# Factorization machine: x as the standing operand, V streaming, and the last rows converted in the DMA

### What does this kernel compute?

```python
# x: (1024, 50000) int32 of 0 and 1; V: (50000, 64) float32; bias: (50000, 1)
xf = x.astype(V.dtype)
xv = xf @ V
sum_sq = jnp.sum(xv * xv, axis=-1)
sq_sum = xf @ jnp.sum(V * V, axis=-1)
second_order = 0.5 * (sum_sq - sq_sum)
linear = g_bias + xf @ bias
return linear + second_order[:, None]
```

### What does the change do?

The tiles of x become the weights (8 loads of 128 batch columns a tile), and the three parts of V with their c column (3 x 66 = 198 columns) stream. The batch then lies in the partitions of the sums, two blocks of 198 columns in each of four banks. V comes and is split two chunks ahead, after the second check of a chunk. In the last three chunks each chunk comes in four transfers. The last 7 tiles are brought by GpSimd with six transfers that convert int32 to bf16 on the way, started when the second-last transfer of the last chunk has landed; they go straight to TensorE and to the check. The end sums the parts in the free dimension, squares on ScalarE and reduces on VectorE. The path for wide x is one loop with buffers of its own.

```diff
+AHEAD = 2
+PIECES = [(0, 2, P, 0, BATCH), (2, 2, P, 0, BATCH), (4, 1, P, 0, BATCH), (JOINED, 1, P, 0, BATCH),
+          (JOINED + 1, 1, LAST_ROWS, 0, BANK), (JOINED + 1, 1, LAST_ROWS, BANK, BATCH)]
+HALF_PIECE = [4, 5]
-WCOLS = 2 * P
+PART = F + 2
+WCOLS = NPARTS * PART
...
+        def piece_bf(i):
+            t, n, rows, lo, hi = PIECES[i]
+            return x_tail[0:rows, t * BATCH + lo:(t + n - 1) * BATCH + hi]
...
-            for s in range(SLOTS - 1):
-                reload_row(BODIES - 1, s)
...
+            for s in range(SLOTS):
+                c = CHUNKS - SLOTS + s
+                sp.wait_ge(x_checked, (c - SLOTS + 1) * SUBS)
+                for k in range(SUBS):
+                    with_v = k == SUBS - 1 and c + AHEAD <= CHUNKS
+                    words = slice(k * CHUNK * BATCH, ROW_WORDS if with_v else (k + 1) * CHUNK * BATCH)
+                    sp.dma_start(row_in[s][:, words], x_main[c, :, words]).then_inc(last_sub_landed[s * SUBS + k], 16)
...
+        @block.gpsimd
+        def _(pool):
+            pool.wait_ge(last_sub_landed[BODY_SUBS - 2], 16)
+            for i, (t, n, rows, lo, hi) in enumerate(PIECES):
...
+                pool.dma_start(piece_bf(i), src).then_inc(piece_landed[i], 16)
...
+            for h in range(HALVES):
+                act.wait_ge(half_summed, h + 1)
+                nc.scalar.copy(half_banks(hi_sb, h), half_part(h, 0)).then_inc(hi_copied, 1)
             act.wait_ge(g_landed, 16)
...
+            for h in range(HALVES):
+                act.wait_ge(xv_ready, h + 1)
+                nc.scalar.activation(half_of(xv_sq, h), half_of(xv, h)[:, :, 0:F], ACT.Square).then_inc(squared, 1)
+                nc.scalar.activation(linear[:, h * HCOLS:(h + 1) * HCOLS], half_of(xv, h)[:, :, F],
+                                     ACT.Identity, bias=g_sb[:, :]).then_inc(linear_ready, 1)
...
+            def prepare_ahead(body, s, first, last):
+                c = body * SLOTS + s
+                if last and s == SLOTS - 1:
+                    return
+                if last and s == SLOTS - AHEAD:
+                    split(v_part(s, TAIL), w_bf_tail, TAIL, tail_prep_step, 0, w_tail_ready)
+                    return
...
+                if not first or s >= 1:
+                    dve.wait_ge(step_summed, c * SUBS)
+                split(v_part(s, GROUP), w_bf[(s + AHEAD) % SLOTS], GROUP, prep_step, (c + AHEAD) * PREP_STEPS, w_ready)
...
+                        check(body, s * SUBS + k)
+                        if k == (SUBS - 1 if last else 1):
+                            prepare_ahead(body, s, first, last)
...
+            for i in range(HALF_PIECE[0] - 1):
+                checks = check_piece(i, BATCH, checks)
+            dve.wait_ge(piece_checked, checks)
+            fold(BANK)
+            dve.wait_ge(top_folded, 2)
+            for i in range(HALF_PIECE[0] - 1, len(PIECES)):
+                checks = check_piece(i, BANK, checks)
+            dve.wait_ge(piece_checked, checks)
+            nc.vector.tensor_reduce(top_of_row[:, :], top_bits[:, 0:BANK], AX_X, ALU.max).then_inc(top_folded, 1)
...
+            for h in range(HALVES):
+                dve.wait_ge(half_summed, h + 1)
+                dve.wait_ge(hi_copied, h + 1)
+                nc.vector.tensor_tensor(half_banks(hi_mid, h), half_part(h, 1), half_banks(hi_sb, h), ALU.add).then_inc(mid_added, 1)
+                dve.wait_ge(mid_added, h + 1)
+                nc.vector.tensor_tensor(half_banks(xv, h), half_part(h, 2), half_banks(hi_mid, h), ALU.add).then_inc(xv_ready, 1)
             dve.wait_ge(wide_counted, 1)
             nc.vector.tensor_copy(wide_count[:, :], count_ps[0:1, 0:1]).then_inc(flag_ready, 1)
+            for h in range(HALVES):
+                cols = slice(h * HCOLS, (h + 1) * HCOLS)
+                dve.wait_ge(squared, h + 1)
+                nc.vector.reduce_sum(sum_sq[:, cols], half_of(xv_sq, h), AX_X).then_inc(squares_summed, 1)
+                dve.wait_ge(squares_summed, h + 1)
+                dve.wait_ge(linear_ready, h + 1)
+                nc.vector.scalar_tensor_tensor(y_sb[:, cols], sum_sq[:, cols], 0.5, linear[:, cols],
+                                               ALU.mult, ALU.add).then_inc(y_ready, 1)
...
+            def block_of(q):
+                return acc[:, q // 2, q % 2 * WCOLS:(q % 2 + 1) * WCOLS]
...
+            def multiply_tile(x, w, blocks, first=False):
...
+                for n, q in enumerate(blocks):
+                    mm = nc.tensor.matmul(block_of(q), x[:, n * P:(n + 1) * P], w, start=first and q % 2 == 0,
+                                          stop=False, skip_group_check=True)
                 return mm
```

More of the change, by code:

```diff
@@ L21 @@
 COLS = BATCH // P
+HCOLS = COLS // HALVES
 GROUP = 8
@@ L35 @@
 LAST_ROWS = VOCAB - (TILES - 1) * P
-assert CHUNKS % SLOTS == 0 and BODY_SUBS % RING == 0
+assert CHUNKS % SLOTS == 0 and BODY_SUBS % RING == 0 and HALVES == 2
 X_WORDS = GROUP * BATCH
@@ L42, with fm_kernel @@
 PITCH = -(-ROW_WORDS // 64) * 64
[L45 to L53, removed]
-WCOLS = 2 * P
-C_AT = 3 * F
+JOINED = TAIL - 2
+JOINED_ROWS = JOINED * P
+PIECES = [(0, 2, P, 0, BATCH), (2, 2, P, 0, BATCH), (4, 1, P, 0, BATCH), (JOINED, 1, P, 0, BATCH),
+          (JOINED + 1, 1, LAST_ROWS, 0, BANK), (JOINED + 1, 1, LAST_ROWS, BANK, BATCH)]
+HALF_PIECE = [4, 5]
+assert TAIL * BATCH <= X_WORDS
 NPARTS = 3
+PART = F + 2
+WCOLS = NPARTS * PART
 PREP_STEPS = 10
 BF16_256 = 0x4380
-def fm_kernel(nc, x_main, x_tail, x_last, v_start, g_bias, out):
+def fm_kernel(nc, x_main, x_joined, x_ends, v_all, g_bias, out):
     with ExitStack() as ctx:
@@ L126, in fm_kernel @@
         flag_ready = sem("flag_ready")
-        wide_row_landed = [sem(f"wide_row_landed{s}") for s in range(SLOTS)]
-        wide_piece_landed = [sem(f"wide_piece_landed{i}") for i in range(len(PIECES))]
+        wide_x_landed = sem("wide_x_landed")
+        wide_v_landed = sem("wide_v_landed")
         wide_x_converted = sem("wide_x_converted")
@@ L148, in v_part, with half_part, half_of, half_banks @@
             return row_in[s][:, X_WORDS:X_WORDS + n * VB].bitcast(F32)
-        def piece_in(i):
-            _, _, n, rows = PIECES[i]
-            return row_in[0][0:rows, PIECE_AT[i]:PIECE_AT[i] + n * BANK]
+        def piece_bf(i):
+            t, n, rows, lo, hi = PIECES[i]
+            return x_tail[0:rows, t * BATCH + lo:(t + n - 1) * BATCH + hi]
+        def half_part(h, q):
+            banks = acc[:, h * 2:h * 2 + 2, 0:2 * WCOLS].rearrange("p k (b w) -> p k b w", w=WCOLS)
+            return banks[:, :, :, q * PART:q * PART + VB]
+        def half_of(t, h):
+            return t[:, h * HCOLS:(h + 1) * HCOLS, :]
+        def half_banks(t, h):
+            return half_of(t, h).rearrange("p (k b) w -> p k b w", b=2)
         block = ctx.enter_context(nc.Block())
@@ L157, in _, with load_row @@
         def _(sp):
[L158 to L169, removed]
+            def load_row(c, s):
+                sp.dma_start(row_in[s][:, :], x_main[c, :, 0:ROW_WORDS]).then_inc(row_landed[s], 16)
             def reload_row(body, s):
                 sp.wait_ge(x_checked, (body - 1) * BODY_SUBS + (s + 1) * SUBS)
-                load_row(row_landed, body * SLOTS + s, s)
+                load_row(body * SLOTS + s, s)
+            sp.dma_start(v_first[:, :].rearrange("p (c w) -> p c w", w=V_WORDS),
+                         v_all[0:AHEAD, :, :].rearrange("c p w -> p c w")).then_inc(v_first_landed, 16)
+            for s in range(SLOTS):
+                load_row(s, s)
+            sp.dma_start(g_sb[:, :], g_bias[:, :]).then_inc(g_landed, 16)
             with sp.Fori(1, BODIES - 1) as body:
@@ L196, in _, with load_wide @@
             with sp.If(wide > 0):
[L197 to L206, removed]
+                def load_wide(c):
+                    sp.dma_start(row_in[0][:, 0:X_WORDS], x_main[c, :, 0:X_WORDS]).then_inc(wide_x_landed, 16)
+                    sp.dma_start(v_wide[:, :], v_all[c, :, :]).then_inc(wide_v_landed, 16)
+                load_wide(0)
+                with sp.Fori(1, CHUNKS) as c:
+                    sp.wait_ge(wide_chunk_summed, c)
+                    load_wide(c)
+                sp.wait_ge(wide_chunk_summed, CHUNKS)
+                at = JOINED * BATCH
+                sp.dma_start(row_in[0][:, 0:at], x_joined[:, :]).then_inc(wide_x_landed, 16)
+                sp.dma_start(row_in[0][:, at:at + BATCH], x_ends[0:P, :]).then_inc(wide_x_landed, 16)
+                sp.dma_start(row_in[0][0:LAST_ROWS, at + BATCH:at + 2 * BATCH], x_ends[P:P + LAST_ROWS, :]).then_inc(wide_x_landed, 16)
+                sp.dma_start(v_wide[:, :], v_all[CHUNKS, :, :]).then_inc(wide_v_landed, 16)
                 sp.wait_ge(wide_y_ready, 1)
@@ L210, in _, with convert @@
             sp.wait_ge(y_stored, 16)
+        @block.gpsimd
+        def _(pool):
+            pool.wait_ge(last_sub_landed[BODY_SUBS - 2], 16)
+            for i, (t, n, rows, lo, hi) in enumerate(PIECES):
+                if t < JOINED:
```

(203 more changed lines are left out.)

120 lines of the change are left out of this document (48 added, 72 removed).

### What does the profiler show before the change?

How to read it: one execution, slowest core, us unless ns; L and a number is a source line. 1 busy time by engine, 2 the same in 40 slices (tenths; PEclk the granted TensorE clock), 3 DMA queues, 4 the chain that set the end, 5 groups by cost and what they waited for, 6 DMA issues and landing times.

```text
span 527.6 us, 5830 instructions
## 1 busy us (share of the span) xinstructions
PE 383.8 (73%) x1549; PEld 151.8 (29%) x1581; DVE 437.5 (83%) x757; ACT 361.1 (68%) x206; POOL 0.2 (0%) x4
## 2 busy tenths in 40 slices
PE   0677766876877778678768777786796677577792
PEld 0223322332323323223323323232232222222332
DVE  6687787887888788888878887887888788888895
ACT  0776667767775776677577667767775776677791
POOL 0000000000000000000000000000000000000000
PEclk9998999889889889899898898898889999999996
DMA  8999999999999999999999999999999999999950
GB/s 358 447 402 447 432 425 431 444 433 423 428 441 441 423 428 431 441 433 423 431 444 436 423 428 439 433 433 425 428 444 436 423 428 439 441 425 427 403 205 2
DMA packets 8982, 217.93 MB, mean 413 GB/s; under 512 B 1264, under 2 KB 1264, under 8 KB 2448
## 3 DMA queue, kind: packets, MB, share of 16 engines
q1 hardware_dynamic: 8976, 217.85, 96.4%
HBM read 217.85 MB, written 0.00 MB: 413 GB/s over the span
## 4 chain that ended last, share of the span: by engine, by line
DMA 61%; DVE 20%; issue 10%; ACT 6%; PE 1%; DVEq 0%; SPq 0%; ACTq 0%
DMA row_in<-x_main 61%; DVE top_bits L308 13%; ACT x_bf L224 6%; DVE w_bf L281 1%; DVE v_rest L284 1%; DVE v_sum L286 1%; DVE w_bf L299 1%; DVE c_rest L297 1%; DVE w_bf L288 1%; DVE v_sq L282 1%; DVE w_bf L295 1%; ACT x_bf L237 1%; DVE c_full L290 0%; PE y_ps L428 0%; SPq L159 0%
## 5 line engine op out<-in xcount | busy, mean ns | idle before, releaser
L224 ACT CAST x_bf<-row_in 128x2048 bf16<-128x2048 int32 x192 | 350.3, 1895 | 153.3 <-DMA row_in<-x_main 150.2
L422 PE MATMUL acc_hm<-x_bf,w_bf 128*128 128x512 bf16 x752 | 244.1, 407 | 132.3 <-ACT x_bf L224 130.7
L308 DVE TENSOR_TENSOR top_bits<-top_bits,x_bf 128x2048 uint16<-128x2048 uint16 (+1 forms) x200 | 240.2, 1201 | 78.1 <-ACT x_bf L224 67.5
L422 PE MATMUL acc_lc<-x_bf,w_bf 128*128 128x512 bf16 x753 | 239.9, 400 | 0.8
L422 PEld LDWEIGHTS acc_hm<-x_bf,w_bf 128*128 128x128 bf16 x768 | 67.3, 102 | 257.5 <-ACT x_bf L224 168.3
L422 PEld LDWEIGHTS acc_lc<-x_bf,w_bf 128*128 128x128 bf16 x768 | 79.2, 103 | 103.0 <-issue 21.7
L293 DVE TENSOR_TENSOR w_bf<-v_rest,w_bf 128x512 bf16<-128x512 f32 x48 | 33.2, 693 | 0.0
L286 DVE TENSOR_REDUCE v_sum<-v_sq 128x8 f32<-128x512 f32 (+1 forms) x49 | 33.1, 676 | 0.0
L282 DVE TENSOR_TENSOR v_sq<-row_in 128x512 f32<-128x512 f32 (+1 forms) x48 | 32.8, 683 | 0.0
L284 DVE TENSOR_TENSOR v_rest<-row_in,w_bf 128x512 f32<-128x512 f32 x47 | 32.1, 684 | 0.0
L288 DVE CAST w_bf<-v_rest 128x512 bf16<-128x512 f32 x48 | 20.0, 416 | 0.0
(11 more groups left out here) (37 smaller groups left out, 25.6 us busy)
## 6 DMA issues: line engine op xcount, KB each, us to landing
row_in<-x_main SPq DMA_DIRECT2D x47, 4356.0 KB, 19.7
row_in<-x_main SPq DMA_DIRECT2D x4, 1024.0 KB, 15.3
row_in<-x_tail SPq DMA_DIRECT2D x6, 512.0 KB, 17.6
row_in<-x_last SPq DMA_DIRECT2D x2, 160.0 KB, 16.9
v_first<-v_start SPq DMA_DIRECT2D x1, 260.0 KB, 2.8
row_in<-x_main SPq DMA_DIRECT2D x1, 260.0 KB, 10.2
g_sb<-g_bias SPq DMA_DIRECT2D x1, 0.5 KB, 32.8
out<-y_sb SPq DMA_DIRECT2D x1, 4.0 KB, 1.4
```

Source lines behind the costliest of these rows:

```text
L224: nc.scalar.copy(x_bf[at % RING][:, :], x_sub(s, k)).then_inc(x_converted, 1)
L308: nc.vector.tensor_tensor(top, top, x_bf[at % RING][0:rows, 0:width].bitcast(U16), ALU.max).then_inc(x_checked, 1)
L422: mm = nc.tensor.matmul(acc[h][:, :], cols, x_bf[at % RING][:, x_at:x_at + BANK], start=start, stop=False)
```

### How long did it take before?

| | |
|---|---|
| time, median of 3 | 530.25 us (530.08 to 530.47) |
| profiled execution | 529.69 us, its span 527.6 us |
| TensorE matmul busy | 383.8 us (73%) |
| VectorE busy | 437.5 us (83%) |
| ScalarE busy | 361.1 us (68%) |
| HBM read | 217.85 MB, 413 GB/s over the span |
| ScalarE idle for x to land (L224) | 150.2 us |
| check of 2 tiles (L308), VectorE | 200 of 1201 ns |
| chain that ended last | DMA row_in 61%, VectorE 20% |

### What was predicted before the run?

The DMA was to bound the middle at 10.3 us a chunk. At the end, pieces landing at 510 to 514, plus 4.7 and 4.55 us, gave 519 to 523; with 2.6 us, 522 to 526. Predicted 523.5 us, between 519.0 and 529.0.

### Did it help?

Change in run time: -1.5%.

The kernel after takes 522.03 us (521.68 to 522.44) against 530.16 us for the kernel before on the same chip: ratio 0.9847, 95% interval 0.983 to 0.9864, or 8.1 us less. The profiled execution took 522.44 us, its span 520.5 us; that of the kernel before took 529.69 us with a span of 527.6 us, so the two traces differ by 7.1 us and not by the 8.1 us of the medians.

A forecast was written before the change was run, and what follows sets the result against it.

The forecast's parts named there:

- The middle gives nothing, since the DMA sets the pace: Between 60 and 450 us: DMA always busy at 433 GB/s, 10.3 us a chunk, same bytes moved, so no gain.
- TensorE needs 6.4 us a chunk, by the 0.10 us load as a floor: Middle: 64 matmuls of 198 columns a chunk, each counted at the visible 0.10 us weight load, 6.4 us instead of 6.9.
- VectorE works 10 us a chunk: Middle: VectorE keeps 4 checks of 1.2 us and one split of about 5 us, 10 us a chunk.
- The end is where the gain is, from the last checks and splits queued on VectorE: End: 19.6 us run on after the DMA; the last chunk loses its split, pieces need no ScalarE, 1.85 us weighing goes.
- The pieces land at 510 to 514 us, and the output follows the last one after 4.7 us: End: pieces land 2 to 6 us later than before; check, maximum, flag, additions, reductions and gaps then take 4.7 us.
- 4.55 us for the store: End: from the output value to the end of the span, 4.55 us for the store, both before and after.
- The 2.6 us added from span to time: After the span: 2.6 us between span and time, turning 519 to 523 us into 522 to 526.
- The way to a slower end, converting transfers at half the rate: End: 3.3 MB at 215 GB/s takes 15.4 us, pieces land at 520, time about 532 us; slower given 0.09.

### Why was the prediction right, and where its sum was not?

The main cause of the 8.1 us is that VectorE finishes the checks of the last chunks 4.5 us earlier (fold of the running maximum at 506.38 instead of 510.91 us). It does so because the last three chunks come in four transfers each, so that ScalarE and VectorE work on them while they land, together with V split two chunks ahead, which takes a split out of the last chunk. These two alone, put on the old kernel, took 525.84 us, 4.7 us less. With the third- and second-last chunk loaded whole again the change lost 3.8 us and the fold went to 509.70; with V one ahead again, four parts kept, it lost 2.5 us and the fold went to 508.40. With both taken back (and the last rows converted by ScalarE) the kernel took 527.55 us and the fold went to 511.63. So by the folds the two add up, in single executions: the loads in four are worth 3.2 to 3.3 us and V two ahead 1.9 to 2.0, with or without the other. The remaining parts of the span's 7.1 us are 1.6 us for a shorter way from the fold to the output and 0.9 us behind the output.

The forecast came true at its place, the end, and by its direction. That 522.03 us lies so close to 523.5 is luck: the sum followed the landing of the last pieces, which doesn't set the end, and its errors cancel (points 5 and 6).

1. "The middle gives nothing, since the DMA sets the pace": right. 433 and 432 GB/s between 60 and 450 us; the conversions of successive chunks start 10.32 us apart in both kernels.

2. "TensorE needs 6.4 us a chunk, by the 0.10 us load as a floor": the term was off, harmlessly. On the fully granted clock 16 matmuls of 198 columns take 1.54 us, of which the first's own 0.25 is latency: (1.54 - 0.25) / 15 = 0.086 us each, under the 0.097 us of a load, since loads overlap too. But the granted clock was 0.87 over the middle where the kernel before had 0.93, and a chunk kept the array busy 7.28 us in a stretch at 0.83. All of it is under 10.32 us. The Trainium skill, "TensorE: Matmul & The Clock Gate", section "Back-to-back issue gap", gives N / 2.4 + 2.5 ns as the gap of an isolated matmul on the fast clock, by which an estimate for 198 columns is 85 ns. The trace's 86 ns agrees, though here the matmuls run in a stream with a load ahead of each, for which the section calls this formula too low at small N.

3. "VectorE works 10 us a chunk": too high; it is busy 8.71 us of 10.32. So the middle leaves it slack. It was late at the end because it got the last chunks in bursts and had one more split in the last one.

4. "The end is where the gain is, from the last checks and splits queued on VectorE": right, and the largest term. The prediction let that queue end at 508 us; the last check ended at 510.88. What it saw was only the split that leaves the last chunk. It did not name the loads in four, which the diff shows; this is the step that was missing, and it was worth 3.8 us when taken back.

5. "The pieces land at 510 to 514 us, and the output follows the last one after 4.7 us": the landing was right at its early end (the last products start at 510.53), but the landing doesn't set the end. The sum has VectorE free when the last piece lands; it reaches that piece at 512.85 us, 2.3 us later, and needs 4.0 us from there to the output. So from the last landing to the output it was 6.4 us, not 4.7. Leaving out VectorE's checks of these rows made the kernel 2.1 us faster.

6. "4.55 us for the store": it was 3.61, and before it was not the store, which landed 1.4 us after its issue, but TensorE's sequencer (last section). The 2.6 us added from span to time were also too much, as they set a median against the span of another execution; the profiled ones have 2.1 and 1.9. The excess of 1.7 us in point 5 nearly cancels against these two and the early landing, so 522.03 us falls close to the predicted 523.5 by a sum whose middle terms were not the ones at work.

7. The way to a slower end, converting transfers at half the rate, did not come. Between 505 and 510.5 us they moved 204 GB/s counted in bf16 written, twice that in int32 read. By the Trainium skill, "DMA: Bandwidth & Descriptors", section "SWDGE vs HWDGE vs iDMA", a transfer that casts can only be issued by GpSimd. The trace shows it on GpSimd's queue, with the six issues 0.54 to 0.67 us each; no run tried another engine. With plain int32 transfers and ScalarE converting instead, the kernel took 523.02 us, about 1 us more, within overlapping intervals.

8. The standing operand and the new sums alone took 527.55 us, 2.7 us less than before: VectorE's way from the fold to the output is 10.5 us against 12.1, and the end behind the output is shorter. The two measured parts, 4.7 and 2.7 us, sum to 7.4 of the 8.1; the converting transfer, up to 1 us, is in neither, and the difference is within the intervals.

Something was also given back: V for two chunks in the first transfer takes 3.8 us to land instead of 2.8, and ScalarE's first conversion starts at 14.92 instead of 14.11 us.

### What carries over to other kernels?

In a kernel that the DMA fills to the last microsecond, the time is the DMA's plus what the engines still owe when it ends. Look at the engine whose queue runs without a pause to the end, and at the grain in which its work arrives: load the last large blocks in the pieces that the next engine takes, and move every job that isn't tied to the last data to an earlier block. Faster engines in the middle buy nothing there.

### What was not expected of the hardware?

Behind the output the two kernels wait for different things. The waits of SyncE, which issues the store (total, times, longest; a q behind an engine's name stands for its sequencer), before and after:

```profile
SPq L66 <- PEq L66: 2.9, 1, 2.9
```

```profile
SPq L67 <- DMA out<-y_sb: 2.0, 1, 2.0
SPq L67 <- PEq L67: 0.2, 1, 0.2
```

Before, the store had landed 1.4 us after its issue, and the end waited 2.9 us for TensorE's sequencer; after, it waits for the store and 0.2 us for that sequencer. With the old TensorE program and V two ahead it was 3.1 us, and in every kernel with the new one 0.2. The trace shows what the sequencer does in that time: it branches over the path for wide x, which is skipped. This branch, before and after (min/median/max in ns, first and last start):

```profile
L468 PEldq COMPARE_BRANCH  x1: 3349/3349/3349, 523.9 to 523.9; - x1
```

```profile
L477 PEldq COMPARE_BRANCH  x1: 352/352/352, 516.7 to 516.7; - x1
```

The branch takes 3.3 us in both kernels with the old TensorE program and 0.35 us in all six with the new one, where the skipped path became a short loop. The saving of 3.0 us shortens the end by 0.9 only, because the store, the same 4 KB, now takes longer to land:

```profile
out<-y_sb SPq DMA_DIRECT2D x1, 4.0 KB, 1.4
```

```profile
out<-y_sb SPq DMA_DIRECT2D x1, 4.0 KB, 3.2
```

It lands after 2.9 to 3.2 us in the six new kernels. Why wasn't tried, nor what it is in the old path that makes its branch long. The flag that decides the branch is also ready earlier (515.85 instead of 522.97 us, against the output at 516.89 and 523.05). By an estimate from these rows that alone would nearly have done: a branch of 3.35 us from 516.74 ends at 520.09 us, and the store lands at 520.16.
